# Sliding-window attention over blocks of 64 queries and 128 keys, two blocks on the partitions

### What is the reference?

```python
def _L2_attn_ref(x, Wq, Wk, Wv, Wo, bo):
    NUM_HEADS, WINDOW = 16, 64
    b, l, d = x.shape                      # 8, 256, 128
    h, w = NUM_HEADS, WINDOW
    dh, p = d // h, w // 2                 # 8, 32
    q = (x @ Wq.T).reshape(b, l, h, dh)
    xp = jnp.pad(x, ((0, 0), (p, p), (0, 0)))
    k = (xp @ Wk.T).reshape(b, l + 2 * p, h, dh)
    v = (xp @ Wv.T).reshape(b, l + 2 * p, h, dh)
    win_idx = jnp.arange(l)[:, None] + jnp.arange(w)[None, :]
    kw, vw = k[:, win_idx], v[:, win_idx]
    scores = jnp.einsum('blhd,blwhd->blhw', q, kw) / np.sqrt(dh)
    attn = jax.nn.softmax(scores, axis=-1)
    return jnp.einsum('blhw,blwhd->blhd', attn, vw).reshape(b, l, d) @ Wo.T + bo

x = x + _L2_attn_ref(_layernorm(x), ...)
```

### What does the change do?

A half is worked on in four blocks of 64 queries instead of two of 128. A block of 64 queries needs 128 keys, so two blocks lie on the partitions (0 to 63 and 64 to 127) and two beside each other: a head's scores are 128 x 256 instead of 128 x 384. The scores come from matmuls with 64 columns of weights and 128 columns of data, the mask from two matmuls a bank with 256 columns. One bank now holds the transposed probabilities of a whole half: VectorE copies those of the even halves and ScalarE those of the odd ones. The values are projected for the four overlapping key blocks and kept in two buffers, the second in `qz`, which is cleared beside the first. Two score banks are declared as one tensor, so that one instruction takes the maxima of both heads.

```diff
                     put(layer, -4 if b == 0 else at + 5, ("k", b))
-                    put(layer, -3 if b == 0 else at + 8, ("v", b))
+                    put(layer, -3 if b == 0 else at + 6, ("v", b))
                 else:
...
-        psS = [ctx.enter_context(nc.psum_tensor(f"psS{i}", [P, 512], F32)) for i in range(2)]
+        score_banks = [ctx.enter_context(nc.psum_tensor(n, [P, 1024], F32)) for n in ("psS", "psOM")]
+        psS = [score_banks[0][:, 512 * i:512 * i + 512] for i in range(2)]
         psT = [ctx.enter_context(nc.psum_tensor(f"psT{i}", [P, 512], F32)) for i in range(2)]
-        psO = [ctx.enter_context(nc.psum_tensor(f"psO{i}", [P, 512], F32)) for i in range(2)]
-        psM = [ctx.enter_context(nc.psum_tensor(f"psM{i}", [P, 512], F32)) for i in range(2)]
+        psO = [ctx.enter_context(nc.psum_tensor("psO0", [P, 512], F32)), score_banks[1][:, 0:512]]
+        psM = [ctx.enter_context(nc.psum_tensor("psM0", [P, 512], F32)), score_banks[1][:, 512:1024]]
         psH = [psS[0], psS[1], psT[0], psT[1]]
...
-            n = 2048 if layer == "L2a" else 1024
-            at = 640 + (0 if layer == "L2a" else n * (b % 2))
-            return kv[:, at:at + n].rearrange("p (c h d) -> p c h d", h=16, d=32)
+            if layer == "L2a":
+                return (kv[:, 640:2688], qz[:, 2048:4096])[b % 2].rearrange("p (c h d) -> p c h d", h=16, d=32)
+            at = 640 + 1024 * (b % 2)
+            return kv[:, at:at + 1024].rearrange("p (c h d) -> p c h d", h=16, d=32)
...
+        def block_prob(m, i):
+            return prob[:, m % 4, 256 * i:256 * i + 256]
+        def block_turned(m):
+            return turned(m % 4)
...
-                last = kv[:, 640:2688].rearrange("p (x d) -> p x d", d=32)
-                link(g.memset(kv[:, 640:2688], 0.0))
-                g.memset(last[:, :, 8:9], 1.0).then_inc(s_vones, 1)
-                if layer == "L2a":
-                    pool.wait_ge(s_vones, vones_no[layer] - 1)
-                    g.memset(last[0:64, 32:64, 8:9], 0.0).then_inc(s_vones, 1)
+                for room in (kv[:, 640:2688], qz[:, 2048:4096])[0:2 if layer == "L2a" else 1]:
+                    link(g.memset(room, 0.0))
+                    g.memset(room.rearrange("p (x d) -> p x d", d=32)[:, :, 8:9], 1.0).then_inc(s_vones, 1)
                 pool.wait_ge(s_vones, vones_no[layer])
...
-                    ago = 1 if layer == "L2a" else 2
                     act.wait_ge(s_vones, vones_no[layer])
-                    if b >= ago:
-                        act.wait_ge(s_quad_pv, quad0[layer] + 4 * (b - ago + 1))
+                    if b >= 2:
+                        act.wait_ge(s_quad_pv, quad0[layer] + 4 * (b - 1))
                     raw = m[:, :].rearrange("p (c h d) -> p c h d", h=16, d=8)
                     if layer == "L2a":
-                        copy(v_wide(layer, b)[:, 0:2, :, 0:8], raw[:, 0:2])
-                        ins = copy(v_wide(layer, b)[64:128, 2:4, :, 0:8], raw[64:128, 2:4])
+                        ins = copy(v_wide(layer, b)[:, :, :, 0:8], raw)
                     else:
...
                     for t in range(T):
-                        ins = a_.activation(prob_of(n, h)[:, K * t:K * t + K], half_banks(m)[i][:, K * t:K * t + K], ACT.Exp,
-                                            bias=crest[:, m % 2, i, t:t + 1])
+                        if layer == "L2a":
+                            ins = a_.activation(block_prob(m, i)[:, P * t:P * t + P], half_banks(m)[i][:, P * t:P * t + P],
+                                                ACT.Exp, bias=crest[:, m % 2, i, t:t + 1])
+                        else:
+                            ins = a_.activation(prob_of(n, h)[:, K * t:K * t + K], half_banks(m)[i][:, K * t:K * t + K],
+                                                ACT.Exp, bias=crest[:, m % 2, i, t:t + 1])
                     ins.then_inc(s_half_exp, 1)
...
                         copy(out_turned(n), psO[0][:, 0:256]).then_inc(s_quad_out, 1)
-                    if 0 <= z < NH:
+                    if layer == "L2a" and 0 <= z < NH and z % 2:
+                        act.wait_ge(s_half_tr1, 2 * q0 + z + 1)
+                        if z >= 4:
+                            act.wait_ge(s_quad_pv, q0 + z // 2 - 1)
+                        copy(block_turned(z), psT[1][:, :]).then_inc(s_half_t1, 2)
+                    elif layer != "L2a" and 0 <= z < NH:
                         H = 2 * q0 + z
...
                     if layer == "L2a":
-                        for i, at in enumerate((0, P, P // 2, P + P // 2)):
-                            ins = mm(m[:, P * i:P * i + P], xpad[:, b % 2, at:at + P], w(layer, "wv"), start=True, stop=True)
+                        for i in range(4):
+                            ins = mm(m[:, P * i:P * i + P], xpad[:, b % 2, 64 * i:64 * i + P], w(layer, "wv"), start=True, stop=True)
                     else:
...
                         for i in range(2):
-                            mm(banks[i][:, 0:2 * K], identb[:, :], band[:, :, :].rearrange("p h k -> p (h k)"),
-                               start=True, stop=False)
+                            for u in range(2):
+                                mm(banks[i][64 * u:64 * u + 64, 0:256].rearrange("p (t k) -> p t k", t=T),
+                                   identb[:, 64 * u:64 * u + 64], band[:, :, 64 * u:64 * u + P], start=True, stop=False)
+                        for t in range(T):
+                            for u in range(2):
+                                for i in range(2):
+                                    at, q = 32 * (2 * (m % 2) + i), P * t + 64 * u
+                                    ins = mm(banks[i][64 * u:64 * u + 64, P * t:P * t + P], q_masked(b, r)[at:at + 32, q:q + 64],
+                                             k_of(layer, b)[at:at + 32, q:q + P], start=False, stop=t == T - 1)
+                        ins.then_inc(s_half_qk, 1)
+                        return
                     for t in range(T):
...
                             at = 32 * (2 * (m % 2) + i)
-                            keys = k_of(layer, b)[at:at + 32, P * t:P * t + K] if layer == "L2a" else k_of(layer, b)[at:at + 32, :]
-                            ins = mm(banks[i][:, K * t:K * t + K], q_masked(b, r)[at:at + 32, P * t:P * t + P], keys,
-                                     start=layer != "L2a", stop=layer != "L2a" or t == T - 1)
+                            ins = mm(banks[i][:, K * t:K * t + K], q_masked(b, r)[at:at + 32, P * t:P * t + P],
+                                     k_of(layer, b)[at:at + 32, :], start=True, stop=True)
                     ins.then_inc(s_half_qk, 1)
+                def turn_blocks(m):
+                    H = 2 * q0 + m
+                    if m >= 2:
+                        pe.wait_ge((s_half_t0, s_half_t1)[m % 2], 2 * q0 + m - m % 2)
+                    for i in range(2):
+                        pe.wait_ge(s_half_exp, 2 * H + i + 1)
+                        for t in range(T):
+                            ins = across(psT[m % 2][:, 256 * i + P * t:256 * i + P * t + P], block_prob(m, i)[:, P * t:P * t + P])
+                        ins.then_inc((s_half_tr0, s_half_tr1)[i], 1)
...
                     vw = v_wide(layer, b)
-                    for kt in range(2):
-                        for t in range(T if layer == "L2a" else 1):
+                    if layer == "L2a":
+                        for j in range(4):
                             for h in range(4):
-                                part = slice(P * t, P * t + P) if layer == "L2a" else slice(0, 256)
-                                ins = mm(psO[0][32 * h:32 * h + 32, part], vw[:, 2 * kt + t if layer == "L2a" else kt, 4 * r + h, :],
-                                         turned(h)[:, 256 * kt:256 * kt + 256][:, part], start=kt == 0 and t == 0,
-                                         stop=kt == 1 and (t == T - 1 or layer != "L2a"))
+                                at = 256 * (h % 2) + 64 * j
+                                ins = mm(psO[0][32 * h:32 * h + 32, 64 * j:64 * j + 64], vw[:, j, 4 * r + h, :],
+                                         block_turned(2 * n + h // 2)[:, at:at + 64], start=True, stop=True)
+                    else:
+                        for kt in range(2):
+                            for h in range(4):
+                                ins = mm(psO[0][32 * h:32 * h + 32, 0:256], vw[:, kt, 4 * r + h, :],
+                                         turned(h)[:, 256 * kt:256 * kt + 256], start=kt == 0, stop=kt == 1)
                     ins.then_inc(s_quad_pv, 1)
...
                     if 0 <= z < NH:
-                        turn(z)
+                        (turn_blocks if layer == "L2a" else turn)(z)
                     if z % 2 and 0 <= (z - 3) // 2 < NH // 2:
...
                     dve.wait_ge(s_half_qk, H + 1)
+                    if layer == "L2a":
+                        both = score_banks[m % 2].rearrange("p (i c) -> p i c", i=2)[:, :, 0:256]
```

(12 more changed lines are left out.)

### Where does the old version spend its time?

The page is one execution under the profiler, slowest core; times in us unless marked ns, Lnnn a source line. Parts: engine busy times, 40 slices in busy tenths (PEclk is TensorE's granted clock), DMA queues, the critical chain, the costliest instruction groups (busy, mean ns, idle before and its releaser), DMA issues. The chain is left out here.

```text
span 2615.4 us, 48588 instructions
## 1 busy us (share of the span) xinstructions
PE 2231.2 (85%) x16173; PEld 1688.4 (65%) x16173; DVE 1589.9 (61%) x4329; ACT 1217.5 (47%) x3526; POOL 792.1 (30%) x1458
## 2 busy tenths in 40 slices
PE   5989799996876898898999799789965999993497
PEld 4666577774654676887777566578844677773264
DVE  3777566565345565676666577578865565664523
ACT  2667465662223564223766577522221555651132
POOL 2111355342651342233010466400000333330154
PEclk9999799998898998999999799889986999996698
DMA  5000000001121000000000000000020000000012
GB/s 177 2 1 1 1 3 6 3 6 67 42 72 55 2 1 1 1 2 29 2 2 2 1 2 2 1 1 1 1 97 0 1 5 4 5 3 5 11 42 78
DMA packets 28312, 48.24 MB, mean 18 GB/s; under 512 B 4786, under 2 KB 21634, under 8 KB 26818
## 3 DMA queue, kind: packets, MB, share of 16 engines
q1 hardware_dynamic: 22948, 34.63, 3.9%
q0 software_dynamic: 5120, 10.50, 1.3%
HBM read 36.72 MB, written 8.42 MB: 17 GB/s over the span
## 5 line engine op out<-in xcount | busy, mean ns | idle before, releaser
L737 POOL TENSOR_SCALAR prob<-prob,share 128x256 f32<-128x256 f32 x640 | 294.0, 478 | 484.3 <-DVE share L2154 484.3
L955 ACT ACTIVATE prob<-psS,peak 128x256 f32<-128x256 f32 x640 | 294.4, 472 | 246.7 <-DVE peak L2130 246.7
L665 POOL TENSOR_TENSOR rstd<-ve,mhalf 128x2 f32<-128x2 f32 x104 | 72.6, 698 | 718.2 <-DVE ve L1761 718.1
L1174 PEld LDWEIGHTS psT<-ident,prob 128*128 128x128 f32 x2048 | 229.5, 145 | 91.0 <-issue 77.5
L1174 PE MATMUL psT<-ident,prob 128*128 128x128 f32 x2048 | 286.9, 285 | 0.6 <-ACT probT L860 0.6
L2130 DVE TENSOR_REDUCE peak<-psS 128x2 f32<-128x512 f32 x320 | 206.1, 686 | 129.6 <-PE psS L1313 129.6
L1313 PE MATMUL psS<-qz 64*128 64x256 f32 x1280 | 181.5, 402 | 8.9 <-ACT prob L955 8.9
L1341 PE MATMUL psO<-probT,kv 128*64 128x256 f32 x1280 | 173.4, 392 | 5.7 <-DVE probT L2161 5.7
L860 ACT ACTIVATE probT<-psT 128x512 f32<-128x512 f32 x256 | 153.4, 599 | 14.4 <-PE psT L1174 13.1
L2161 DVE COPY probT<-psT 128x512 f32<-128x512 f32 x160 | 110.5, 691 | 64.5 <-PE psT L1174 64.5
L860 ACT ACTIVATE kv<-psM 128x128 f32<-128x128 f32 (+2 forms) x128 | 40.3, 315 | 220.2 <-PE psM L1174 191.6
(11 more groups left out here) (441 smaller groups left out, 5475.5 us busy)
## 6 DMA issues: line engine op xcount, KB each, us to landing
wA<-in_L0f_up SPq DMA_DIRECT2D x1, 2048.0 KB, 16.3
wA<-in_L0f_down SPq DMA_DIRECT2D x1, 2048.0 KB, 20.8
wA<-in_L0f_b SPq DMA_DIRECT2D x1, 2048.0 KB, 7.3
wA<-in_L3f_gate SPq DMA_DIRECT2D x1, 2048.0 KB, 7.7
wA<-in_L3f_up SPq DMA_DIRECT2D x1, 2048.0 KB, 12.2
wA<-in_L3f_down SPq DMA_DIRECT2D x1, 2048.0 KB, 16.6
wB<-in_L1f_w SPq DMA_DIRECT2D x3, 512.0 KB, 8.7
wA<-in_L2f_gate SPq DMA_DIRECT2D x1, 1152.0 KB, 4.9
```

The lines of the kernel that those rows point to most:

```text
L665: g.tensor_tensor(rstd[:, :], ve[:, :], mhalf[:, :], ALU.pow).then_inc(s_rstd, 1)
L737: ins = g_.tensor_scalar(z, z, share[:, 2 * (g % 2) + i, t:t + 1], 1.0, ALU.mult, ALU.mult)
L955: ins = a_.activation(prob[:, 2 * (g % 2) + i, 256 * t:256 * t + 256], psS[i][:, 256 * t:256 * t + 256], ACT.Exp, bias=peak[:, i, t:t + 1] ...
L1174: return nc.tensor.transpose(out_, in_, ident[:, :])
```

### What were the times without the change?

| | before |
|---|---|
| median of three runs | 2618.16 us (2617.96 to 2623.47) |
| profiled execution, and its span | 2617.18 us, 2615.4 us |
| PE (TensorE matmul) busy in the span | 2231.2 us, 85% |
| DVE (VectorE), ACT (ScalarE), POOL (GpSimd) busy | 1589.9, 1217.5, 792.1 us |
| instructions with `band`, first and last start | 1228.9 and 1428.9 us |
| PE, DVE, ACT busy in 1300 to 1340 us | 39.88, 26.05, 27.77 us |

### Did it help?

Faster: a run takes 1.7% less time than it did.

| | before | after |
|---|---|---|
| median of four runs each | 2620.02 us | 2574.66 us (2574.2 to 2577.21) |
| ratio to before | | 0.9828, 95% interval 0.9811 to 0.9845 |
| span of the profiled execution | 2615.4 us | 2575.5 us |
| first projection of the stage to the first instruction of the next stage on VectorE (`nanf`) | 1224.99 to 1447.4: 222.4 us | 1226.06 to 1404.7: 178.6 us |
| of it, to the values of quad 4 (the fifth) | 39.2 us | 43.9 us |

The kernel is 1.7% faster, 45.4 us by the medians. In the two profiled executions the stage that was changed is 43.8 us shorter. The gain lies in the 27 quads behind its beginning, 27 x 1.79 = 48.3 us; its beginning became 4.7 us longer. The rest of the program differs from one execution to the next, whatever the kernel: in the eight profiled executions of this document it took between 2390 and 2398 us.

What follows compares the result with a forecast made beforehand. TensorE was taken to bound the changed stage: 1.4 us saved a quad, 45 us in 32, less 1.8 us and a little more for clearing and 4 for waits, left 39 us; 2579 us forecast, range 2560 to 2602.

Steps and rivals of the forecast that it cites:

- TensorE bounds the stage: In the changed stage TensorE is busy 39.88 of 40 us at full clock, so the sum is its work per quad.
- Half of the transposes gone: Eight transposes hold TensorE some 0.9 us; half of them go, saving 0.4 to 0.45 us a half, 0.85 a quad.
- The values with half the columns: Values take 1.01 us; 0.5 if columns set the pace, near 1.0 if instruction issue does; 0.25 taken off.
- Mask and scores: With both query blocks side by side, scores save 0.2 us a half, mask a tenth; 0.3 expected per quad.
- the way to a slower kernel that was feared: Small score tiles run one at a time: 2.2 us more a quad, 2661 us; slower by over 0.2% had chance 0.06.
- Together 1.4 us a quad: Savings on transposes, values, scores and mask in the changed stage: 1.4 us a quad, 45 us in 32 quads.
- 2 us for the second clearing and 4 for waits on exponentials: Losses: GpSimd's clearing ahead of the first queries, 1.8 us and a little more; TensorE waiting for exponentials, 4 us.

### Why was the prediction right, and which of its terms were off?

The main cause of the measured 45.4 us (2620.02 to 2574.66) is that TensorE has less to do for each quad of four heads, in a stage where it works without pause: a quad went from 6.44 to 4.65 us, 48.3 us over the 27 quads from the fifth on. TensorE was busy 39.88 of 40 us there before and 39.77 after. Two runs tie the time to that engine: with each transpose made twice, so that a half has eight again, a quad took 0.80 us more of the 0.86 us that were added; with about half of the work given back that VectorE had lost (3.5 us busy a quad instead of 2.8, and 4.2 before the change) it took only 0.06 us more. ScalarE, which is busy 30.01 of 40 us, was not tested by itself.

- **TensorE bounds the stage, so its durations can be summed.** Right, as above.
- **Half of the transposes gone saves 0.85 us a quad.** The timeline shows 0.78: the two groups of a quad went from 0.93 and 0.88 us to 0.59 and 0.44.
- **The values with half the columns, priced at 0.25 us as a middle between 0.5 and nothing.** Mis-sized. They went from 1.01 to 0.58 us, 0.43 less: it is nearly all in the columns, as the number of instructions is the same.
- **Mask and scores, priced at 0.3 us a quad.** Mis-sized. The prediction's own figures for the two query blocks side by side on the array were 0.2 us for the scores and 0.1 for the mask of a half (two heads), 0.6 a quad, and it took only half of that. They went from 1.27 to 0.93 us a half, 0.68 a quad. That the blocks do run side by side was shown by a kernel that put both on the same 64 partitions: its scores took 1.02 us a half instead of 0.59, and the kernel 2609.16 us. So the way to a slower kernel that was feared, small tiles one at a time and 2661 us, did not happen, and undoing the overlap of the two blocks alone did not make the kernel slower than before (2619.7 us).
- **Together 1.4 us a quad, 45 us.** It was 1.79, which would make 57 us in 32 quads.
- **2 us for the second clearing and 4 for waits on exponentials.** This is the step that failed, and it hid the other error. After the first mask, the trace lists one wait of TensorE for exponentials, 0.43 us; what was missing is the clock. The beginning of the stage, up to the values of the fifth quad, takes 43.9 us after the change. With the clearing moved behind the first queries and one filler matmul, whose result nobody reads, in TensorE's first wait it takes 31.0: the beginning costs 12.9 us, not 6. Moving the clearing alone took 4.5 us off, the filler matmul 8.4 more. The clearing itself is 1.82 us of it; most of the rest is the clock. The prediction took the upper clock for granted from the profile's middle. After the change TensorE stands still for 1.68 us before the first mask, its clock is at 0.50 then, and the blocks' work at that clock did not bring it up for 30 us. The old matmuls, held up by the same clearing, had it back after 10 us. Without the hold-up both kinds had it within 2 us of the first mask: the old ones at about 1230.3 us (mask at 1228.88), the blocks, with the clearing moved, at 1226.0 (mask at 1224.46).

So 39 us were forecast and 45.4 measured because 12 us more were gained in the quads than priced, and 7 us more lost in the beginning; the 1 us that remains is within the program's own spread. The stage alone gives 43.8. That the two errors went opposite ways is luck, and the forecast of 2579 us owes its closeness to it in part.

Of the clock, the Trainium skill, TensorE: Matmul & The Clock Gate, section What's actually happening, says that "the default state is throttled, and activity releases the throttle", and names two states, 1.2 and 2.4 GHz. The two levels agree with this trace, which shows 0.50 and 1.00. TensorE was busy in the records without a pause from 1236 to 1262 us here, and stayed at 0.50 all the while. In the changed kernel the rise came 2 us behind the end of the next batch's value projection (eight passes with 128 x 128 weights, 1258.14 to 1260.15 us), but with the clearing moved it came just before that projection (at about 1249.8 us, the projection started at 1249.98), and with doubled transposes just behind eight of them. Which of the work brings the clock up was not taken apart and stays open.

### What carries over to other kernels?

Where one engine is busy all the time, sum its durations from start to next start in the timeline and do not discount a term without a row that speaks for it: two terms here were halved out of caution and came out nearly whole or more (0.43 of 0.5 us, 0.68 against 0.6). Then look at the stage's first microseconds by themselves. Here a change that made the work of a full TensorE finer, and held up its first mask by 1.7 us, left it at the lower clock for 30 us, so the granted clock of the beginning belongs in the sum. What stands ahead of the first mask (here a clearing that is needed only for the second batch) is worth moving: together with one filler matmul that made the stage 12.5 us shorter, and the kernel 8.4 (2574.66 to 2566.28).

### What did the runs show of the hardware that was not expected?

- With the second clearing moved behind the first queries, TensorE's clock rose at about 1226.0 us and fell from 1.00 to 0.50 again at about 1229.3, behind a wait of 1.14 us (1227.08 to 1228.22). It then stayed down for about 20 us, in which TensorE was busy throughout. In the kernel before, a wait of 0.77 us at the same place left it at 1.00. With one matmul of 128 x 128 by 512 columns in that wait it stayed at 1.00, and the time to the fifth quad fell by 8.4 us (39.4 to 31.0).
- Four float32 matmuls with 32 x 64 weights ran side by side: 16 passes of 128 columns in 0.59 us from start to next start, and in 1.02 us when both query blocks were put on the same 64 partitions.
- 32 passes of the values, with 64 columns each and four side by side, took 0.58 us, 0.018 us a pass. As many passes of 128 columns took 1.01 us before, so that many short instructions cost at most some 0.07 us over half of that.
